# Covariance stage: ScalarE's order of variance and diagonals, and fewer fillers around Newton's products

### What is the reference?

```python
x_var = jnp.var(X.reshape(N, C, -1), axis=-1, ddof=1)
h = x_var @ fc1_w.T
mu = h.mean(-1, keepdims=True); var = h.var(-1, keepdims=True)
h = (h - mu) / jnp.sqrt(var + LN_EPS) * ln_g + ln_b
y = jax.nn.sigmoid(jax.nn.relu(h) @ fc2_w.T)          # the gate
Sigma = 1.0 / m * I + EPS * jnp.einsum('gdm,gem->gde', xc, xc)
rTr = 1.0 / jnp.trace(Sigma, axis1=1, axis2=2)[:, None, None]
Sigma_N = Sigma * rTr
P = jnp.broadcast_to(I, (G, D, D))
for _ in range(3):                                    # Newton's steps
    P3 = P @ P @ P
    P = -0.5 * P + 1.5 * (P3 @ Sigma_N)
x = x + w * (P @ x) + (1 - w) * (y / scale) * X
```

### What does the change do?

On ScalarE the Ln and Exp of the gate's variance (`hv`, `hr`) come before the two diagonals (`d_pm`, `d_sn`), where they came after. On TensorE the single filler of the loop's first pass is left out, and each of the two groups of three fillers of the second pass becomes a group of two: four fillers are left of the loop's seven. The copies of `x` (`kept_x`), which also stand between the products, and the two fillers ahead of the gate's product stay. The arithmetic is the same.

```diff
             S.activation(rscale[:, :], rscale[:, :], ACT.Exp, scale=-0.5)
+            eng.wait_ge(h_var, 1)
+            act_link(eng, S.activation(hv[:, :], PS[:, BK_H, 16:20], ACT.Ln, bias=K["eps"]))
+            S.activation(hr[:, :], hv[:, :], ACT.Exp, scale=-0.5).then_inc(h_rstd, 1)
             eng.wait_ge(dps_ready, 1)
             S.activation(d_pm[:, :], K["ident"][0:C, 0:C], ACT.Copy, scale=dps[0:C, 1:2])
             S.activation(d_sn[:, :], K["ident"][0:C, 0:C], ACT.Copy, scale=dps[0:C, 0:1]).then_inc(diag_ready, 1)
-            eng.wait_ge(h_var, 1)
-            act_link(eng, S.activation(hv[:, :], PS[:, BK_H, 16:20], ACT.Ln, bias=K["eps"]))
-            S.activation(hr[:, :], hv[:, :], ACT.Exp, scale=-0.5).then_inc(h_rstd, 1)
...
                     kept_x(0)
-                    keep_warm(1, BK_Z)
                 else:
-                    keep_warm(3, BK_Z)
+                    keep_warm(2, BK_Z)
                 eng.wait_ge(pp_ready, it + 1)
                 eng.wait_ge(psn_ready, it + 1)
...
                     E.matmul(PS[:, BK_S, 0:C], pp[:, :, :], ps_[:, :], start=True, stop=True).then_inc(p3s_ps, 1)
-                    keep_warm(3, BK_Z)
+                    keep_warm(2, BK_Z)
```

### Where does the old version spend its time?

The page is one execution under the profiler, slowest core; times in us unless marked ns, Lnnn a source line. Parts: engine busy times, 40 slices in busy tenths (PEclk is TensorE's granted clock), DMA queues, the critical chain, the costliest instruction groups (busy, mean ns, idle before and its releaser), DMA issues. The chain is left out here.

```text
span 197.2 us, 3094 instructions; the slowest of 8 cores (193.2 to 197.2 us)
## 1 busy us (share of the span) xinstructions
PE 171.1 (87%) x1178; PEld 75.5 (38%) x1178; DVE 144.6 (73%) x223; ACT 104.2 (53%) x186; POOL 86.3 (44%) x61
## 2 busy tenths in 40 slices
PE   0979999899999999999999999597767577979982
PEld 0424454222221226874434443364343344323430
DVE  0783898899988999567520499969999999952511
ACT  2010586696866696541252987836684655801240
POOL 1000039999995912003005508647857667500000
PEclk9996999999999999999999999979999999999998
DMA  5991000000000000000300013100000000000001
GB/s 157 279 284 72 3 0 5 0 2 3 0 0 3 0 0 0 3 2 3 106 2 0 2 42 84 37 0 0 0 0 3 0 0 0 0 0 3 0 0 53
DMA packets 2478, 5.67 MB, mean 29 GB/s; under 512 B 416, under 2 KB 672, under 8 KB 2464
## 3 DMA queue, kind: packets, MB, share of 16 engines
q1 hardware_dynamic: 2384, 5.35, 9.4%
q10 hardware_dynamic: 80, 0.13, 0.2%
HBM read 4.43 MB, written 0.26 MB: 24 GB/s over the span
## 5 line engine op out<-in xcount | busy, mean ns | idle before, releaser
L1711 POOL TENSOR_TENSOR hc<-hS,cs 128x1024 f32<-128x1024 f32 x15 | 35.2, 2355 | 15.2 <-PE PS L1517 6.9
L706 POOL TENSOR_TENSOR uS<-eS,vS 128x1024 f32<-128x1024 f32 x14 | 27.2, 1974 | 26.7 <-DVE uS L1000 26.7
L1702 DVE TENSOR_TENSOR_SCAN hS<-da,PS 128x1024 f32<-128x1024 f32 x16 | 36.6, 2287 | 1.8 <-ACT da L1626 0.4
L1633 ACT ACTIVATE cs<-PS 128x1024 f32<-128x1024 f32 x15 | 15.4, 1024 | 17.4 <-PE PS L1511 17.3
L1517 PE MATMUL PS<-cst,hc 128*128 128x128 f32 x104 | 15.0, 289 | 11.0 <-POOL hc L1711 11.0
L408 PE MATMUL PS<-sel 128*128 128x512 bf16 x83 | 21.9, 380 | 0.0
L1010 DVE TENSOR_TENSOR on<-PS,rden 128x1024 f32<-128x1024 f32 x16 | 19.4, 1213 | 2.1 <-PE PS L932 1.3
L1694 DVE TENSOR_TENSOR PS<-dtu,PS 128x1024 f32<-128x1024 f32 x16 | 19.4, 1212 | 2.0 <-PE PS L1494 1.9
L1019 DVE STREAM_TRANSPOSE oT<-on 128x1024 f32<-128x1024 f32 x16 | 19.9, 1245 | 0.6
L1517 PEld LDWEIGHTS PS<-cst,hc 128*128 128x128 f32 x104 | 12.1, 147 | 17.0 <-POOL hc L1711 16.3
L1626 ACT ACTIVATE da<-dt,An 128x1024 f32<-128x1024 f32 x16 | 18.3, 1142 | 0.0
(11 more groups left out here) (308 smaller groups left out, 264.0 us busy)
## 6 DMA issues: line engine op xcount, KB each, us to landing
x<-in_x SPq DMA_DIRECT2D x3, 512.0 KB, 6.7
x<-in_x SPq DMA_DIRECT2D x2, 256.0 KB, 8.0
cst<-in_consts SPq DMA_DIRECT2D x1, 512.0 KB, 10.0
rope<-in_rope SPq DMA_DIRECT2D x1, 512.0 KB, 3.5
pb<-in_pack_b SPq DMA_DIRECT2D x1, 414.0 KB, 9.3
taps<-in_band SPq DMA_DIRECT2D x1, 256.0 KB, 9.0
sel<-in_select SPq DMA_DIRECT2D x1, 256.0 KB, 9.8
stack<-xhi SPq DMA_DIRECT2D x4, 64.0 KB, 2.4
```

What stands on the lines that cost most here:

```text
L706: G.tensor_tensor(*weighted(k, hh), ALU.mult).then_inc(u_pool, 1)
L1702: V.tensor_tensor_scan(hS[:, n % RING, :], da[:, n % RING, :], banks(b_bank(n)), 0.0, ALU.mult, ALU.add).then_inc(scan_done, 1)
L1711: G.tensor_tensor(hc[:, n % HC_RING, :], hS[:, n % RING, :], cs[:, n % CS_RING, :], ALU.mult).then_inc(hc_done, 1)
```

### What were the times without the change?

| what | before |
|---|---|
| time, median of 2 runs | 199.75 us (198.78 to 200.71) |
| the profiled execution's own time | 198.97 us |
| its span, slowest core (all eight) | 197.2 us (193.2 to 197.2) |
| PE busy, share of the span | 171.1 us, 87% |
| DVE busy | 144.6 us, 73% |
| ACT busy | 104.2 us, 53% |
| POOL busy | 86.3 us, 44% |
| mean granted TensorE clock, core 6 (others) | 0.979 (0.986 to 0.997) |
| granted clock, 85 to 110 us, core 6 | 1.00 |
| granted clock, 110 to 140 us, core 6 | 0.94 |

### What happened to the run time?

Change in run time: -1.1%.

| what | before | changed |
|---|---|---|
| time, median | 199.93 us | 196.66 us |
| plain mean | 199.70 us (16 executions) | 196.91 us (18 executions) |
| ratio to before, 95% interval | | 0.9885 (0.9851 to 0.9918) |
| span of the profiled execution, slowest core | 197.2 us | 195.1 us (193.5 to 195.1) |
| product of the variance to product with `mg` | 7.03 us | 6.02 us |

By the ratio the change makes the kernel about 2.3 us faster: 1.15% of 199.9.

What follows compares the result with a forecast made beforehand. It took a chain of small operations from ScalarE to VectorE to TensorE as the bound, no engine at its limit. From 199.75 us it subtracted 0.4 and 0.4 us, giving 198.95 us; it predicted 199.0 us, range 197.8 to 200.5 us.

Steps and rivals of the forecast that it cites:

- The earlier variance gives 0.4 us in the chain: ScalarE's Ln ahead of the diagonals starts about 0.5 us earlier; the covariance's first VectorE operation gains 0.4 us.
- The first pass's filler gives nothing, since VectorE's gate scaling comes last: First pass on TensorE: removing its filler gains nothing; the next Newton matrix waits behind VectorE's gate scaling, ending at 91.61.
- Two fillers fewer in the second pass give 0.4 us: Second pass on TensorE: one filler less per group of three saves 0.2 us each, 0.4 us together.
- The sum is 0.8 us, 198.95 us in all: Whole kernel: the savings add to 0.8 us, all on the path to the end, giving 198.95 us.
- the fillers hold it at 1.00 here: TensorE's clock in the changed stretch: claimed to be held at 1.00 by the fillers.
- The strongest other way: fewer fillers let the clock fall: Start of the next stage: a fallen TensorE clock doubles matrix work at most, about 201.5 us; no separate chance given.

Runs made afterwards that it cites:

- its copy: The kernel before, unchanged, timed again for the spans of its single cores: 200.43 us, ratio 1.0013 (0.9968 to 1.0058).

### Why was the prediction wrong?

**The main cause.** The kernel before lost time that its one profile didn't show: in most executions some cores' TensorE clock fell to half (1.2 of 2.4 GHz) just behind the first Newton product, for 6.8 us on every core of it whose profile shows the fall, and the stage took up to 10.1 us there instead of 7.0. The time is that of the slowest of eight cores, so a few such cores set it. The new order feeds TensorE without a pause ahead of those products, and no core of 144 showed the mean clock of such a fall any more (0.975 or less; 87 of 472 before). The order alone, with all fillers kept, gave 2.1 of the 2.3 us (ratio 0.9896) while its chain got only 0.47 us shorter. Tried from both sides: one filler more ahead of the gate's product, old order kept, left the stage at 7.03 us and removed the falls (0 of 96 cores, against 24 of 176 of the kernel before on the same chip); the new order with the two fillers ahead of the gate's product taken out brought them back on eight cores of eight and gave 200.72 us, a ratio of 1.007 to the kernel before. The falls are settled by this; the time is less so, as the kernel with one filler more came to a ratio of 0.9971 with an interval (0.9925 to 1.0016) that holds no change, and to a plain mean 1.0 us lower.

The Trainium skill bears on this in "TensorE: Matmul & The Clock Gate", section "A second HAM failure mode: psum-queue depth-cycling": in a bf16 kernel that cycles through the PSUM banks, frequent short idle moments between groups of matmuls made the clock go back and forth. The runs here, with small fp32 products, agree in kind: around the gate's product the products paused for 0.17 us in the kernel before and 0.22 us with the new order and no fillers there, and both fell; with one filler more it was 0.05 us, with the new order none, and neither fell. Since taking the fillers out also took away work, the runs don't tell whether the pauses or the amount of work decides. Its section "HAM oscillation — how this bites in real kernels" tells of long waits for a DMA; by that alone this stage, whose products pause for a fifth of a microsecond, would not have been suspected, and the measurement decides.

**Step by step.** *The earlier variance gives 0.4 us in the chain.* Right: 0.48 us. The covariance's first VectorE operation was bounded by its product, as forecast, at 1.60 us after the variance's.

*The first pass's filler gives nothing, since VectorE's gate scaling comes last.* Wrong, by a small sum: 0.17 us. The scaling does come last for the next Newton matrix, and the operation that makes that matrix starts 1.70 us after the first product instead of 1.73. But the fp32 products of `kept_x(1)`, copies of `x` that the kernel needs, stand in TensorE's queue behind the filler and the product, and with the filler they still ran when the matrix was ready. The next product then started 0.40 us after the matrix's operation began; without the filler, 0.26 us.

*Two fillers fewer in the second pass give 0.4 us.* Right: 0.21 and 0.15 us. Why the second is less isn't settled: `mg` is complete at 91.96 us and the second filler's product at 92.11, just where the product with `mg` starts.

*The sum is 0.8 us, 198.95 us in all.* The chain's sum measured 1.01 us. The failed step is the one that took this chain for all there was, with "the fillers hold it at 1.00 here" of the clock: it put the kernel's own clock falls at nothing, on the word of one execution. They were there in 47 of 59, and ending them is most of the 2.1 us that the order alone gave. The range's lower end, 197.8 us, lies above the measured 196.66.

*The strongest other way: fewer fillers let the clock fall.* The right suspect, on the wrong side of the change. The clock was falling already, and the forecast looked at the three fillers that go, not at the pause that the new order closes. In the profile of before it stood as a wait of 0.62 us of TensorE's weight loads for VectorE's last operation on the gate. The suspicion wasn't empty either: with the old order and only the three fillers taken out, 11 of 96 cores fell, each to a mean clock of 0.965 or less where most fallen cores before read 0.974, and the plain mean was 200.09 us against 199.79, though the chain was 0.53 us shorter.

**What the numbers don't settle.** By plain means the kernel before, its copy included, took 199.83 us and the changed one 196.91, 2.9 us apart; the chain holds 1.0 of it. With one filler more ahead of the gate's product, a kernel of the old chain without falls, the mean was 198.59: 1.2 us for the falls (1.0 us against the kernel before on the same chip) and 1.7 us for the rest, against 1.0 us by the traces. Much of this gap is the draw of two other falls, at about 15 and 127 us; the first lies ahead of the change, and the second showed on five of eight profiled cores before and on four of eight after. The profiled cores that have both read a mean clock of 0.978 to 0.982. Executions without any core at 0.983 or less took 197.63 us on average with one filler more (6 of 12), 197.21 with the new order alone (5 of 12) and 196.44 with the whole change (9 of 18): 1.2 us from first to last, near the chain's 1.0. These groups are small and were picked after the fact, so whether the changed kernel gains a little elsewhere stays open. Why a core falls in one execution and not in another wasn't tested either.

### What carries over to other kernels?

Look at the granted clock of every core in more than one execution before calling a stretch safe; a profile whose cores all read 1.00 can be the lucky draw, and the scatter of the times is a hint to take another. In this kernel, pauses of about 0.2 us between TensorE's products, ahead of a chain of small ones, went with a loss of up to 3 us behind them, so what brings the next operand sooner can be worth more than its own length. A filler in such a pause cost nothing here and removed the falls, though its gain in time wasn't clear of the scatter. A filler in the chain costs time: 0.15 to 0.21 us each here.

### What did the runs show of the hardware?

- The fall in this stage lasted 6.8 us on most cores and 10.2 us on two (cores 1 and 5 of the new order without the two fillers); the falls at about 15 us and 127 us lasted 3.4 us. Those cost about 1.7 us and 1.3 us: the step from L844 to L852 took 3.6 us instead of 2.0, and the way from `mg`'s product to TensorE's last product took 99.1 us with the fall at 127 us at its fullest, and 97.8 us without it.
- VectorE's scaling of the gate, 128x4 elements, took 0.59 us where a like operation on `ey` took 0.45 and plain ones 0.15 to 0.18. It ended at 90.06 us in the changed kernel, just after GpSimd's `xg` (88.44 + 1.60 = 90.04), and at 91.61 before, where `xg` ended at 91.59. The operation on `ey` ended 0.03 us after the first of `xg`'s two halves on every core of both profiles. So both seem to wait for GpSimd; no run took `xg` away. The Trainium skill, "SBUF — State Buffer", section "SBUF: two separate sides", says that the two engines share a pair of ports, and that whichever starts first, GpSimd or a VectorE operation of the kinds that need the pair, holds it for its whole instruction. The times agree with it; whether these two operations are of those kinds isn't shown.
